# First six id loads on ScalarE's queue, and a new order of transposes, layer units and one gram piece in the last turn

**Profile.** One profiled execution on the slowest core, in us unless ns is written; L12 is line 12 of the kernel. 1 busy time (PEld: TensorE's weight loads), 2 busy tenths in 40 slices (PEclk: granted clock), 3 DMA queues, 4 the chain that ended last, 5 costly groups with the idle time before them and its releaser, 6 DMA issues.

```text
span 357.8 us, 14588 instructions
## 1 busy us (share of the span) xinstructions
PE 323.5 (90%) x6336; PEld 302.9 (85%) x6336; DVE 266.4 (74%) x783; ACT 176.1 (49%) x280; POOL 249.3 (70%) x264
## 2 busy tenths in 40 slices
PE   0667698999799999999999999999999999998796
PEld 0656687888799999999999999998999989997685
DVE  3899989995888858976788658986788678833231
ACT  2353973464335644465535644465435653564414
POOL 6777777777777777777777777777777777775000
PEclk9999999999699999999999999999999999999999
DMA  6999934344521762165323552166315451253130
GB/s 161 255 240 242 280 106 141 95 152 134 159 70 53 223 172 71 53 201 136 112 68 124 169 160 71 55 208 167 87 55 165 125 159 53 58 174 94 44 80 0
DMA packets 33909, 46.26 MB, mean 129 GB/s; under 512 B 20468, under 2 KB 23796, under 8 KB 33845
## 3 DMA queue, kind: packets, MB, share of 16 engines
q1 hardware_dynamic: 24742, 28.00, 27.9%
q0 software_dynamic: 8192, 16.79, 16.9%
q10 hardware_dynamic: 911, 0.53, 0.5%
HBM read 38.21 MB, written 7.09 MB: 127 GB/s over the span
## 4 chain that ended last, share of the span: by engine, by line
PE 45%; POOL 19%; DVE 14%; issue 9%; DMA 8%; SPq 4%; ACT 1%; DVEq 0%
PE select_ps L699 21%; POOL rows_sb L375 19%; DVE onehot L551 9%; PE gram_ps L728 7%; PE mlp_ps L743 6%; PE turn_ps L713 4%; DMA gram_sb<-in_tbl 3%; PE mlp_ps L755 2%; PE mlp_ps L745 2%; SPq L288 2%; DVE tab_lo L521 2%; DMA z_dram<-gram_sb 2%; DMA rows_sb<-in_tbl,idx 1%; DMA half_dram<-gram_sb 1%; DVE gram_sb L563 1%
## 5 line engine op out<-in xcount | busy, mean ns | idle before, releaser
L375 POOL DMA_INDIRECT rows_sb<-in_tbl,idx x256 | 248.4, 970 | 78.8 <-issue 75.9
L551 DVE TENSOR_SCALAR onehot<-ids_sb,row_ids_f 125x256 fp32r<-125x256 int32 x640 | 199.3, 383 | 7.7 <-DMA ids_sb<-in_ids_cols 4.9
L699 PE MATMUL select_ps<-onehot,tab_hi 125*128 125x256 f32 x640 | 166.3, 297 | 22.7 <-DVE onehot L551 12.0
L699 PE MATMUL select_ps<-onehot,tab_lo 125*128 125x256 f32 x640 | 159.1, 285 | 0.0
L699 PEld LDWEIGHTS select_ps<-onehot,tab_hi 125*128 125x128 f32 x640 | 124.0, 194 | 28.7 <-issue 22.3
L699 PEld LDWEIGHTS select_ps<-onehot,tab_lo 125*128 125x128 f32 x640 | 124.2, 194 | 0.0
L413 ACT COPY xt<-turn_ps 128x512 f32<-128x512 f32 (+1 forms) x65 | 79.6, 1228 | 24.7 <-PE turn_ps L713 19.7
L402 ACT COPY xt<-select_ps 128x256 f32<-128x256 f32 x50 | 33.9, 698 | 48.6 <-PE select_ps L699 36.6
L728 PEld LDWEIGHTS gram_ps<-xt 128*27 128x27 f32 x4096 | 43.8, 104 | 16.1 <-issue 7.6
L728 PE MATMUL gram_ps<-xt 128*27 128x27 f32 x4096 | 52.3, 192 | 4.9 <-issue 2.2
L563 DVE COPY gram_sb<-gram_ps 128x432 f32<-128x432 f32 x32 | 19.4, 605 | 45.9 <-PE gram_ps L728 45.6
(11 more groups left out here) (81 smaller groups left out, 266.8 us busy)
## 6 DMA issues: line engine op xcount, KB each, us to landing
ids_sb<-in_ids_cols SPq DMA_DIRECT2D x21, 384.0 KB
z_dram<-gram_sb SPq DMA_DIRECT2D x7, 864.0 KB
rows_sb<-in_tbl,idx POOLq DMA_INDIRECT x256, 2.5
xt<-in_tbl SPq DMA_DIRECT2D x8, 448.0 KB
late<-z_dram SPq DMA_DIRECT2D x84, 26.0 KB
ids_sb<-in_ids_cols SPq DMA_DIRECT2D x17, 128.0 KB, 10.7
x_sb<-in_dense_t SPq DMA_DIRECT2D x8, 128.0 KB
late<-in_w SPq DMA_DIRECT2D x4, 256.0 KB
```

What stands on the lines that cost most here:

```text
L375: gp.indirect_dma_start(out=rows_sb[:, h % 2, f, :], out_offset=None, in_=gathered_tables[f], in_offset=bass.IndirectOffsetOnAxis(ap=idx[: ...
L551: ins = dve.tensor_scalar(onehot[:, (c0 + c) % RING, :], ids_sb[0:VP, p % IDS_SLOTS, at, :], row_ids_f[:, int(k == NS - 1), r:r + 1], None ...
L699: mm = pe.matmul(select_ps[:, s % 2, 0:COLS], tab[:, VAT[k] + r, :], onehot[:, (c0 + c) % RING, :], start=(r == 0 and tab is tab_hi), stop ...
```

**Timings so far.**

- time, median of 3 runs (lowest to highest): 357.86 us (357.84 to 358.66)
- profiled execution: its own time, its span: 359.54 us, 357.8 us
- TensorE matmul busy: 323.5 us (90%)
- VectorE busy: 266.4 us (74%)
- GpSimd busy: 249.3 us (70%)
- ScalarE busy: 176.1 us (49%)
- mean granted TensorE clock: 0.99
- copy of one gram bank by VectorE (L563), mean: 605 ns

**Reference program.**

```python
e = stack([tbl_f[ids[:, f]] for f in range(26)], axis=1)        # (2048, 26, 128)
combined = concatenate([dense[:, None, :], e], axis=1)          # F = 27
inter = einsum('bfd,bgd->bfg', combined, combined)[:, iu, ju]   # upper triangle, 351 pairs
h = concatenate([dense, inter, dense], axis=1)                  # 607
h = maximum(h @ W_top1 + b_top1, 0)                             # 512
h = maximum(h @ W_top2 + b_top2, 0)                             # 256
y = h @ W_top3                                                  # 1
```

**Modification.** The broadcast loads of ids 0 to 5 of the first turn are issued by ScalarE ahead of its other work instead of by SyncE between the tables. In the last turn TensorE's order becomes: transposes of group 2, first gram piece of half 14's second bank, layer unit 0, transposes of group 3, layer unit 1, transposes of group 4, second gram piece. ScalarE and VectorE follow this order.

```diff
@@ SyncE
             for k in range(NS):
-                load_one(k)
+                if k >= 2 * IDS_PART:
+                    load_one(k)
                 load_table(k)
@@ ScalarE, turn
                 if i == LAST:
                     layer1(i - 1, 0)
-                    layer1(i - 1, 1)
                     copy_turned(2 * i + 1, 3)
                     copy_turned(2 * i + 1, 4)
+                    layer1(i - 1, 1)
                     layer1(i - 1, 2)
@@ ScalarE, start
+            for k in range(2 * IDS_PART):
+                act.dma_start(ids_sb[:, k // IDS_PART, k % IDS_PART, :], ids_cols[0:1, k, :].to_broadcast([P, COLS])
+                              ).then_inc(ids_one[k], DMA)
             for k in range(STAGES - 1):
                 split_hi(k)
@@ VectorE
-            copy_gram(2 * LAST, 1)
             split_x_last()
             split_h1(LAST - 1, 0)
+            copy_gram(2 * LAST, 1)
             split_h1(LAST - 1, 1)
@@ TensorE, turn
                 else:
+                    turn_rows(2 * i + 1, 2)
                     grams(2 * i, 1, 0)
+                    layer1(i - 1, 0)
+                    turn_rows(2 * i + 1, 3)
+                    layer1(i - 1, 1)
+                    turn_rows(2 * i + 1, 4)
                     grams(2 * i, 1, 1)
-                    turn_rows(2 * i + 1, 2)
-                    layer1(i - 1, 0)
-                    layer1(i - 1, 1)
-                    turn_rows(2 * i + 1, 3)
-                    turn_rows(2 * i + 1, 4)
```

**After the run.** The edit cost 0.58% of the run time.

In runs taken side by side the changed kernel took 361.24 us (median of 13, 360.24 to 362.25), the kernel before 358.94 us (median of 13). The ratio is 1.0058, 95% interval 1.0036 to 1.0079: slower by about 2.1 us. The forecast was 357.8 us with a range to 359.2 us, so it missed. Of the distance to 361.24 us, about 1.1 us is the kernel before itself, whose median rose from 357.86 us (3 runs) to 358.94 us with more runs; the other 2.3 us is the change. The profiled execution of the changed kernel took 362.25 us, its span is 360.5 us (before: 357.8 us).

What follows compares the result with a forecast made beforehand. GpSimd's 256 gathers bound the kernel, then TensorE's last-turn tail. The start counted nothing and the tail's 1.5 us gain was given back in SyncE's queue: 357.86 - 0.1 = 357.8 us, range 356.6 to 359.2.

Steps and rivals of the forecast that it cites:

- I count nothing for this part: Kernel start: moving six id loads to ScalarE's queue leaves the last gather ending near 328.9 us, so no time counted.
- the sum: Whole kernel: 357.86 - 0.1 = 357.8 us, with the tail's 1.5 us gain given back.
- The tables are issued earlier, by up to about 1 us: Kernel start, SyncE's queue: tables issued up to about 1 us earlier; VectorE and TensorE may run that much ahead.
- The new last turn brings nothing on time: Last turn: half 15's gram starts 1.5 us sooner, but its eight reads still start at 343.2 us, as before.
- the gain was to be given back in SyncE's queue: Last turn: half 14's write issued 3.9 us later; its fifteen reads last until 343.2 us, cancelling the 1.5 us gain.
- A gather lands 2.5 us after issue: Last turn's gathers: group 3 lands near 330.2 us, the last one near 331.4, about 2.5 us after issue.
- The strongest way to slower: Last turn: half 15's write overlaps half 14's reads, both slow, last reads start 1.5 us later: 359.3 us; slower chance 0.20.

**Why the prediction was wrong: the first gather moved.**

The main cause of the measured outcome is that the index load lands later. Every gather waits in one row behind it. ScalarE's six id loads (128 KB each) are issued from 0.81 us on, the same moment as the 8 KB index load on SyncE's queue; that load then took 3.3 us to land instead of 1.7, the first gather started at 4.43 us instead of 2.76, and since GpSimd issues its 256 gathers with only 0.30 us between them, the last one started at 330.58 us instead of 327.96. Three other kernels carry this. With only the id loads moved the kernel took 361.5 us against 359.54 (ratio 1.0054, the whole change 1.0058). With the whole change, but the id loads issued behind the landing of the index load, the first gather was back at 2.69 us and the ratio 1.0007 (0.9979 to 1.0035). With nothing moved and only the first gather held back by 3.0 us the time rose from 358.76 to 361.34 us (ratio 1.0076). The Trainium skill, DMA: Bandwidth & Descriptors, section "Issuing engines are not separate DMA queues", says that transfers started from different engines run on the same 16 DMA engines and interleave, and that a second issuing engine only saves issue time. The trace agrees: the queue was another one, and the small load in the first queue took 1.6 us longer.

Point by point:

- "... the first gather waits only for the index load, which stays first, so the last gather still ends near 328.9 us. I count nothing for this part." This is the step that failed. Its first half is right. But "first" held for SyncE's queue only; it did not keep the load from being slowed by what ScalarE's queue issued at the same moment (3.3 us to land instead of 1.7). The last gather ended at 331.53 us instead of 328.91, and the 2.1 us of the loss stood in the sum as nothing. That the row of gathers paces the kernel had been read rightly; by the run with the gathers held (3.0 us later, 2.6 us lost) most of each microsecond ahead of the first gather comes back as time.
- The tables are issued earlier, by up to about 1 us, and VectorE may run ahead: true in direction, and without effect. Table 3 was issued 1.9 us sooner (4.66 us against 6.59); it landed by 17.36 us instead of 17.99, and bought nothing. In the run where VectorE's first one-hot was 2.7 us later but the gathers on time, nothing was lost beyond the noise.
- The new last turn brings nothing on time: right, with the new last turn alone the ratio was 0.9997 (0.9971 to 1.0024). The way there was half right. The products of half 15 were to start 1.5 us sooner, and the gain was to be given back in SyncE's queue, where the fifteen reads of half 14 would run from 337.1 to 343.2 us. In the whole change with the id loads held behind the index load they ran from 336.17 to 343.49 us, and those of half 15 started at 343.59. That the end came so near is luck: the write of half 14 was back 2.8 us after its issue, not 3.55, and the reads took 0.49 us each, not 0.41. A term was missing from the sum too: the 192 gram products in one run are interrupted for 1.78 to 2.09 us, so that already the first gram of half 15 ended no sooner (335.72 us against 335.71). The new order traded one gap for another: the run of 128 products in which TensorE stood for 1.40 us before is split and has none.
- A gather lands 2.5 us after issue: the time is right, its start is not. In the last turn of the changed kernel a gather whose instruction started at 329.33 us landed at 331.83. The forecast added the 2.5 us to the ends of two instructions (327.66 and 328.91 us) where it had to take their starts (326.34 and 327.96), so it had the rows 1.3 and 0.95 us too late. It is no part of the loss: with the new last turn alone nothing was lost.
- The strongest way to slower was sought in the write of half 15 beside the reads of half 14. The write took 3.28 us instead of 3.10. The reads did take longer, 0.49 us each, but with the new last turn alone no time was lost, so that was not it.
- The size: the first gather came 1.7 us later in the profile, the last 2.6, and the medians differ by 2.3 us. The other 0.9 us arose along the row, where some gathers take longer than 0.95 us: the idle time between them is 77.7 us in both, their own time 248.4 us before and 249.4 us after. From first start to last start the row took 323.5 to 326.2 us in the profiles of seven kernels (the two and five variants), so this part varies by more than it was here. What lengthens single gathers was not tried.

**What to carry to other kernels.**

When one engine issues transfers without a break from its first to its last, a delay of the load that it waits for at the start comes back for the most part (3.0 us later cost 2.6 us): let no other queue issue large loads at the same moment, but have it wait until that load has landed (here one wait brought the ratio from 1.0058 to 1.0007). Loads behind it in its own queue, the next issued 0.46 us after it, did not hold it up (it landed in 1.6 to 1.8 us). "It stays first in its queue" says nothing on when it lands, if another queue starts at the same time. And where the profile shows an engine bound from end to end, ask first what the change does to its first instruction, before working out the last stretch.

**What the runs showed of the hardware.**

- An 8 KB load issued at 0.81 us landed in 1.6 to 1.8 us where the first of the large loads was issued 0.46 us later, behind it in the same queue (the kernel before and four variants). With six loads of 128 KB issued from another queue at the same moment it took 3.3 and 4.1 us (one profile each of two kernels).
- Runs of small products are interrupted. 192 products of 27 columns, about 10 ns apart, were stopped after 153 of them for 2.09, 1.78 and 2.07 us in three kernels; with 12 products of 256 columns put between, the gap was 0.65 us. In the last turn of the kernel before, one run of 128, with 16 other small products ahead of it, was interrupted for 1.40 us after 124 of them, one for 0.76 us after 77, and one that stood behind a wait of 1.63 us not at all. The profile shows no awaited semaphore at these gaps. That it matters what stands in front is shown by the one pair of kernels that differ in the 12 products; that the supply of instructions is what runs dry is only the likeliest reading. The Trainium skill, Runtime: NRT & Kernel Launch, section "Instruction fetch mechanics", says that the fetch is hidden because the sequencer dispatches slower than the buffer fills. These gaps do not fit that, if the reading holds.
- After such gaps the granted clock fell in some profiles, from the level of 2.4 GHz to that of 1.2 GHz. After gaps of 1.74, 1.78 and 2.07 us in gram products, stretches of 3 us had a mean granted clock of 0.51, 0.60 and 0.59 of full speed; in the first of them 12 products of 256 columns took 2.6 us instead of 1.5. After gaps of 1.92 us (the gathers held) and 2.09 us (the changed kernel) it stayed at 1.00.
